# Attention and feed-forward block: w1 conversions four slots later, reciprocal sums applied before the transpose, fewer dummy matmuls

### What does this kernel compute?

```python
h = _layernorm(x)                       # x, ctx: (16, 512, 512)
w = einsum('bhnd,bhmd->bhnm', h, ctx) / sqrt(32)   # 16 heads, |n - m| <= 128
a = einsum('bhnm,bhmd->bhnd', softmax(w), ctx)
x = x + tanh(g_xattn) * a
h = relu(einsum('bsd,hd->bsh', _layernorm(x), w1) + b1)      # w1: (2048, 512)
out = einsum('bsh,dh->bsd', quantize(h, 4, 3), quantize(w2, 4, 3)) + quantize(b2, 5, 10)
x = x + tanh(g_ffn) * quantize(out, 5, 10)
```

### What was edited?

Three things are altered. The w1 conversions start in slot 12 instead of slot 8, and their loads go to a buffer of their own (w1_raw), so that ScalarE no longer waits for the last low parts before it writes hidden values. In the three blocks whose sums come from the matmul with ones, VectorE takes the reciprocal of the whole transposed sums and multiplies the transposed values by it as it copies them out of PSUM, two slots later than the copy was; the four matmuls per block that picked the sums out into rows and the later multiplication by rows are gone, and the addition to x reads the transposed result from PSUM. The dummy matmuls stand in slots 4 to 11 only.

```diff
--- before.py
+++ after.py
@@ -53,7 +53,7 @@
 SELECT_LAG = EXPT_LAG + GRP - 1
 PV_LAG = ST_LAG + 8
 ONES_LAG = PV_LAG + 1
-PICK_AT = HEADS - GRP + ONES_LAG + 2
+RSUM_AT = HEADS - GRP + ONES_LAG + 1
 SPARE = 3 * P
 MAXIMA = slice(512 - P // 2, 512)
 
@@ -75,8 +75,8 @@
 FFN1_RATE, FFN2_RATE = 8, 4
 
 WARM_UP = 24
-FILLED = range(4, 40)
-W1_AT, W1_STEP = 8, 4
+FILLED = range(4, 12)
+W1_AT, W1_STEP = 12, 4
 W2_AT, W2_STEP = FFN_AT - 4, 2
 BULK_AT, BULK_STEP = 16, 8
 
@@ -140,10 +140,6 @@
 
         return [u for n, g, u in unit(t, ONES_LAG, BLOCKS) if sums_on_pe(u)]
 
-    def picks_due(t):
-
-        return [n for n in range(BLOCKS) if t == HEADS * n + PICK_AT and sums_on_pe(GROUPS * n)]
-
     def maxima_due(t, beside_transposed):
 
         return [(n, g, u) for n, g, u in unit(t, NMAXT_LAG, BLOCKS) if sums_on_pe(u) == beside_transposed]
@@ -151,7 +147,7 @@
     T_TILES = [t for t in range(FFN_AT + FFN_SLOTS * HALVES)
                if head(t, ST_LAG, BLOCKS) or ones_due(t) or maxima_due(t, True)]
     S_TILES = [t for t in range(FFN_AT + FFN_SLOTS * HALVES)
-               if head(t, 0, BLOCKS) or picks_due(t) or maxima_due(t, False)]
+               if head(t, 0, BLOCKS) or maxima_due(t, False)]
 
     CLOCK = range(0, FFN_AT + FFN_SLOTS * HALVES + 4)
 
@@ -180,6 +176,7 @@
         packed_q = sb("packed_q", [P, PAIRS, P], F16)
         w1_hi = sb("w1_hi", [P, DC, F], F16)
         w1_lo = sb("w1_lo", [P, DC, F], BF16)
+        w1_raw = sb("w1_raw", [P, W1_STAGES, DC * P], F32)
         w2_q = sb("w2_q", [P, FT, D], F8)
         xt_hi = sb("xt_hi", [P, DC, 2, HALF, P], F16)
         xt_lo = sb("xt_lo", [P, DC, 2, HALF, P], F16)
@@ -189,6 +186,7 @@
         nmax = sb("nmax", [P, 2, P], F16)
         out_t = sb("out_t", [P, GROUPS * P], F32)
         sums_t = sb("sums_t", [P, GROUPS * P], F32)
+        rsum_t = sb("rsum_t", [P, GROUPS * P], F32)
         attn = sb("attn", [P, D], F32)
         y16 = sb("y16", [P, HALF, D], F16)
         y = sb("y", [P, HALF, D], F32)
@@ -250,7 +248,7 @@
         nmax_hi_done, nmax_done, sums_done = sem("nmax_hi_done"), sem("nmax_done"), sem("sums_done")
         nmaxT_done, nmax_rows = sem("nmaxT_done"), sem("nmax_rows")
         st_done, expt_done, sel_done, pv_done = sem("st_done"), sem("expt_done"), sem("sel_done"), sem("pv_done")
-        sums_copied, sums_picked, rsum_done = sem("sums_copied"), sem("sums_picked"), sem("rsum_done")
+        sums_copied, rsum_done = sem("sums_copied"), sem("rsum_done")
         out_copied, outT_done, attn_done, x1_done = sem("out_copied"), sem("outT_done"), sem("attn_done"), sem("x1_done")
 
         stats2_done, aggr2_done, veps2_done = sem("stats2_done"), sem("aggr2_done"), sem("veps2_done")
@@ -316,11 +314,7 @@
 
 
         def w1_stage(f):
-            i = f % W1_STAGES
-            quarter = FT // 4
-            buffer = (hq[:, (i + 1) * quarter:(i + 2) * quarter].rearrange("p f s t -> p (f s t)") if i < 3
-                      else y16[:].rearrange("p t d -> p (t d)"))
-            return buffer.bitcast(F32).rearrange("p (c o) -> p c o", c=DC)
+            return w1_raw[:, f % W1_STAGES].rearrange("p (c o) -> p c o", c=DC)
 
         def w2_stage(k):
             return y[:, k % 2, :]
@@ -556,8 +550,6 @@
                     for f in range(FT):
                         if t == ffn1_done_at(s, f) + 1:
                             act.wait_ge(ffn1_done, s * FT + f + 1)
-                            if s == 0 and f in (FT // 4, FT // 2, 3 * FT // 4):
-                                act.wait_ge(w1_lo_done, 2 * (FT - W1_STAGES + 4 * f // FT))
                             nc.scalar.activation(hq[:, f, s % 2, :], f_bank[(f + 1) % 2][:, 0:HALF * P], ACT.Relu,
                                                  bias=b1_sb[:, f:f + 1], saturate=False).then_inc(hq_done, 1)
                 if t == 12:
@@ -571,7 +563,7 @@
                         for n, h, m in head(t - 1, ST_LAG, BLOCKS):
                             act.wait_ge(st_done, m + 1)
                         if u % GROUPS == 0 and u > 0:
-                            act.wait_ge(sums_picked, u // GROUPS)
+                            act.wait_ge(rsum_done, u // GROUPS)
                         nc.scalar.activation(sums_t[:, u % GROUPS * P:(u % GROUPS + 1) * P], tile[:, SPARE:SPARE + P],
                                              ACT.Copy).then_inc(sums_copied, 1)
                     for n, h, m in head(t - 1, ST_LAG, BLOCKS):
@@ -685,11 +677,17 @@
                     dve.wait_ge(small_in, 64)
                     nc.vector.tensor_copy(b2_q[:], norm2[:, 1, :]).then_inc(b2_ready, 1)
 
-                for n in due(t, OUT_COPY_AT):
+                for n in range(BLOCKS):
+                    if t != HEADS * n + OUT_COPY_AT + (2 if sums_on_pe(GROUPS * n) else 0):
+                        continue
                     dve.wait_ge(pv_done, GROUPS * (n + 1))
                     if n > 0:
                         dve.wait_ge(outT_done, n)
-                    nc.vector.tensor_copy(out_t[:], o_bank[:]).then_inc(out_copied, 1)
+                    if sums_on_pe(GROUPS * n):
+                        dve.wait_ge(rsum_done, n + 1)
+                        nc.vector.tensor_tensor(out_t[:], o_bank[:], rsum_t[:], ALU.mult).then_inc(out_copied, 1)
+                    else:
+                        nc.vector.tensor_copy(out_t[:], o_bank[:]).then_inc(out_copied, 1)
 
                 for n in due(t, STATS2_AT):
                     dve.wait_ge(x1_done, n + 1)
@@ -747,31 +745,39 @@
                     for n, g, u in maxima_due(t, False):
                         dve.wait_ge(nmaxT_done, u + 1)
                         nc.vector.tensor_copy(group_of(queries[ROWS:P, n % QUERIES], g), nmax_broadcast(tile)).then_inc(nmax_rows, 1)
-                    for n in picks_due(t):
-                        dve.wait_ge(sums_picked, n + 1)
+
+                for n in due(t, RSUM_AT):
+                    if sums_on_pe(GROUPS * n):
+                        dve.wait_ge(sums_copied, GROUPS * (n + 1))
                         if n > 0:
-                            dve.wait_ge(attn_done, n)
-                        nc.vector.reciprocal(rsum[:], tile[:, SPARE:SPARE + HEADS]).then_inc(rsum_done, 1)
+                            dve.wait_ge(out_copied, n)
+                        nc.vector.reciprocal(rsum_t[:], sums_t[:]).then_inc(rsum_done, 1)
 
                 if t in range(K_DIRECT):
                     k_even_copy(t, SECOND, kT_done, k_even)
 
                 for n in due(t, ATTN_AT):
                     if not sums_on_pe(GROUPS * n):
-                        dve.wait_ge(attn_done, n)
+                        if GROUPS * n > PE_SUMS:
+                            dve.wait_ge(attn_done, n - PE_SUMS // GROUPS)
                         dve.wait_ge(exp_done, HEADS * (n + 1) - GRP * PE_SUMS)
                         nc.vector.reciprocal(rsum[:], sums[:, n, :]).then_inc(rsum_done, 1)
-                    dve.wait_ge(rsum_done, n + 1)
-                    dve.wait_ge(outT_done, n + 1)
-                    if n > 0:
-                        dve.wait_ge(x1_done, n)
-                    nc.vector.tensor_tensor(by_head(attn[:]), by_head(m_bank[:]),
-                                            rsum[:].unsqueeze(2).broadcast_to([P, HEADS, DH]), ALU.mult).then_inc(attn_done, 1)
+                        dve.wait_ge(rsum_done, n + 1)
+                        dve.wait_ge(outT_done, n + 1)
+                        if GROUPS * n > PE_SUMS:
+                            dve.wait_ge(x1_done, n)
+                        nc.vector.tensor_tensor(by_head(attn[:]), by_head(m_bank[:]),
+                                                rsum[:].unsqueeze(2).broadcast_to([P, HEADS, DH]), ALU.mult).then_inc(attn_done, 1)
                 for n in due(t, X1_AT):
-                    dve.wait_ge(attn_done, n + 1)
                     if n == 0:
                         dve.wait_ge(gates_ready, 1)
-                    nc.vector.scalar_tensor_tensor(out=x1_of(n), in0=attn[:], scalar=tg[:, 0:1], in1=x1_of(n),
+                    if sums_on_pe(GROUPS * n):
+                        dve.wait_ge(outT_done, n + 1)
+                        rows = m_bank[:]
+                    else:
+                        dve.wait_ge(attn_done, n + 1 - PE_SUMS // GROUPS)
+                        rows = attn[:]
+                    nc.vector.scalar_tensor_tensor(out=x1_of(n), in0=rows, scalar=tg[:, 0:1], in1=x1_of(n),
                                                    op0=ALU.mult, op1=ALU.add).then_inc(x1_done, 1)
 
                 for n in range(BLOCKS):
@@ -818,8 +824,10 @@
                         pe.wait_ge(k_packed, n - K_DIRECT + 1)
                     elif kind == "qT":
                         pe.wait_ge(q_packed, n - Q_DIRECT + 1)
+                    elif kind == "out" and sums_on_pe(GROUPS * n):
+                        pe.wait_ge(x1_done, n + 1)
                     elif kind == "out":
-                        pe.wait_ge(attn_done, n + 1)
```

(10 more changed lines are left out.)

### What did one profiled run look like?

The page is one execution under the profiler, slowest core; times in us unless marked ns, Lnnn a source line. Parts: engine busy times, 40 slices in busy tenths (PEclk is TensorE's granted clock), DMA queues, the critical chain, the costliest instruction groups (busy, mean ns, idle before and its releaser), DMA issues.

```text
span 244.6 us, 6748 instructions; the slowest of 8 cores (241.0 to 244.6 us)
## 1 busy us (share of the span) xinstructions
PE 224.2 (92%) x2576; PEld 170.3 (70%) x2576; DVE 148.1 (61%) x461; ACT 156.7 (64%) x428; POOL 89.8 (37%) x143
## 2 busy tenths in 40 slices
PE   6855989988879999999999999999999999999993
PEld 6823555756658888787567888875788886588851
DVE  2494577788785757687998695569757403700022
ACT  3581877766678877987867889887688641133310
POOL 6321496666738954672512222223121110000000
PEclk9996599999997999999999999999999999999999
DMA  4789546652863674237112300000110000110002
GB/s 129 179 146 231 136 126 181 194 146 77 240 189 102 134 207 127 86 100 180 26 43 82 89 9 3 0 3 0 46 47 1 3 0 3 43 43 3 0 3 86
DMA packets 12192, 21.03 MB, mean 86 GB/s; under 512 B 2240, under 2 KB 2240, under 8 KB 12160
## 3 DMA queue, kind: packets, MB, share of 16 engines
q1 hardware_dynamic: 12160, 20.59, 31.1%
HBM read 13.38 MB, written 2.10 MB: 63 GB/s over the span
## 4 chain that ended last, share of the span: by engine, by line
PE 75%; ACT 7%; DMA 6%; DVE 5%; issue 3%; SPq 3%; ACTq 0%; DVEq 0%
PE f_bank L891 32%; PE f_bank L906 10%; PE o_bank L1012 8%; PE t_bank L945 8%; PE s_bank L987 5%; DMA hq<-in_L_ffn_w 5%; PE t_bank L1025 3%; PE m_bank L870 3%; ACT probs_t L584 2%; PE m_bank L846 2%; DMA ctx_sb<-in_ctx 2%; PE f_bank L953 1%; DVE masked L744 1%; ACT queries L588 1%; PE s_bank L972 1%
## 5 line engine op out<-in xcount | busy, mean ns | idle before, releaser
L744 DVE CUSTOM_DVE_ANT_0 masked<-s_bank,mask 128x256 f32<-128x256 f32 (+1 forms) x128 | 61.7, 488 | 28.4 <-PE s_bank L987 26.0
L584 ACT ACTIVATE probs_t<-t_bank 128x256 f32<-128x256 f32 (+1 forms) x128 | 54.8, 435 | 3.8 <-PE t_bank L945 3.3
L479 POOL TENSOR_SCALAR_AFFINE_SELECT probs_t<-probs_t 128x512 f32<-128x512 f32 x48 | 31.1, 665 | 63.5 <-ACT probs_t L584 63.4
L561 ACT ACTIVATE hq<-f_bank,b_sb 128x256 fp8e4<-128x256 f32 x64 | 30.4, 474 | 37.6 <-PE f_bank L891 37.5
L945 PE MATMUL t_bank<-queries,keys 128*128 128x128 f16 x320 | 40.6, 226 | 5.0 <-ACT queries L588 3.7
L987 PE MATMUL s_bank<-keys,queries 96*128 96x256 f16 (+1 forms) x128 | 40.0, 312 | 5.2 <-DVE nmax L744 2.8
L595 ACT ACTIVATE masked<-masked,nbias 128x256 f32<-128x256 f32 (+1 forms) x80 | 44.2, 553 | 0.2 <-DVE nbias L744 0.2
L945 PEld LDWEIGHTS t_bank<-queries,keys 128*128 128x128 f16 x320 | 25.2, 100 | 22.3 <-ACT probs_t L584 11.6
L891 PE MATMUL f_bank<-xt_hi,w_hi 128*128 128x256 f16 x256 | 38.5, 273 | 0.1
L891 PE MATMUL f_bank<-xt_hi,w_lo 128*128 128x256 f16 x256 | 38.4, 272 | 0.0
L891 PE MATMUL f_bank<-xt_lo,w_hi 128*128 128x256 f16 x256 | 38.4, 272 | 0.0
(11 more groups left out here) (103 smaller groups left out, 297.5 us busy)
## 6 DMA issues: line engine op xcount, KB each, us to landing
y<-in_L_ffn_w SPq DMA_DIRECT2D x20, 256.0 KB, 3.0
hq<-in_L_ffn_w SPq DMA_DIRECT2D x12, 256.0 KB, 3.5
x<-in_x SPq DMA_DIRECT2D x8, 256.0 KB, 4.4
ctx_sb<-in_ctx SPq DMA_DIRECT2D x8, 256.0 KB, 3.8
out_y<-y SPq DMA_DIRECT2D x8, 256.0 KB, 2.0
queries<-packed_q SPq DMA_DIRECT2D x14, 128.0 KB, 2.6
keys<-packed_k SPq DMA_DIRECT2D x12, 128.0 KB, 2.6
queries<-packed_q SPq DMA_DIRECT2D x14, 64.0 KB, 2.5
```

Of the source, the lines that this page charges most:

```text
L479: nc.gpsimd.affine_select(out=corner, in_=corner, compare_op=ALU.is_ge, fill=0.0, base=0, pattern=[[0, GRP], [-1 if before else 1, P]], ch ...
L561: nc.scalar.activation(hq[:, f, s % 2, :], f_bank[(f + 1) % 2][:, 0:HALF * P], ACT.Relu, bias=b1_sb[:, f:f + 1], saturate=False).then_inc( ...
L584: nc.scalar.activation(probs_t[:, u % PROBS, h % GRP, 0:width * P], tile[:, 0:width * P], ACT.Exp, scale=SCALE).then_inc(expt_done, 1)
L744: nc.vector.tensor_tensor_reduce(masked[:, m % 3, 0:width * P], tile[:, 0:width * P], mask[:, col:col + width * P], scale, BIG, ALU.add, A ...
```

### What were the times without the change?

| | |
|---|---|
| time, median of 3 runs | 246.28 us (245.73 to 246.52) |
| the profiled execution: time, span of its slowest core | 246.44 us, 244.6 us |
| spans of the 8 cores | 241.0 to 244.6 us |
| mean granted TensorE clock of the cores | 0.970 to 0.993 of full |
| TensorE busy | 224.2 us (92%) |
| ScalarE busy | 156.7 us (64%) |
| VectorE busy | 148.1 us (61%) |
| GpSimd busy | 89.8 us (37%) |
| dummy matmuls of slots 4 to 39 | 36, from 15.6 to 57.4 us, median 379 ns |
| w1 conversions on ScalarE | 16, from 23.9 to 100.8 us, 0.62 us each |

### What was expected?

ScalarE's in-order wait for the first w1 piece was taken to bound the kernel before 25 us, TensorE from 30 us on. 2.1 + 2.0 + 0.3 - 0.9 = 3.5 us off 246.3 gave 242.8 us, range 239.0 to 247.0.

### What happened to the run time?

Run time went up by 5.8%.

| | before | after |
|---|---|---|
| time, median | 246.0 us (245.04 to 246.52, 4 runs) | 260.19 us (259.29 to 260.7, 4 runs) |
| spans of the cores, profiled execution | 241.0 to 244.6 us | 255.7 to 258.7 us |
| mean granted TensorE clock of the cores | 0.970 to 0.993 | 0.941 to 0.960 |
| TensorE busy, slowest core | 224.2 us (92%) | 224.2 us (87%) |
| VectorE busy, slowest core | 148.1 us (61%) | 155.7 us (60%) |

The change makes the kernel slower by a factor of 1.0577 (95% interval 1.0541 to 1.0612), 14.2 us.

The account below looks back on a forecast made before the run.

Parts of the forecast that it names:

- VectorE's total stays about equal: VectorE in the blocks' division: the copy becomes the multiplication, the reciprocal replaces the later one, so its total hardly changes.
- 0.3 us of gain for removing the picking matmuls: Three blocks lose 0.79 us of picking matmuls, but the transpose waits for reciprocal and multiplication; only 0.3 us counted in all.
- TensorE's 2.13 us of idleness come back: Ahead of 25 us: w1 conversions four slots later let ScalarE take the exponentials first, saving TensorE's 2.13 us wait.
- the later w1 pieces would cost the feed-forward part nothing: Feed-forward part: the last w1 piece is ready some two slots before TensorE needs it, so nothing new is paid.
- 2.0 us from shorter slots: Dummies leave 28 slots; four slots took 5.04 us with them, 4.56 without; seven steps give 3.4 us, 2 counted.
- 0.9 us for one more fall of the clock: Real work alone does not always hold the clock at 1.0; 0.9 us taken off for one more short drop.
- The rival named: Without dummies, slowest core's half-rate stretches grow some 15 us between 25 and 60 us; ends at 249 us; slower 0.16.

### Why was the prediction wrong?

A time of 242.8 us (239.0 to 247.0) was forecast, 3.5 us less than before; the kernel took 260.19 us, 14.2 us more, outside the range and on the other side.

**The main cause.** VectorE now takes the reciprocal of all 128x512 transposed sums, where it took that of 16 columns. One such instruction lasts 3.35 us against 0.25 us, and it stands in front of the transpose of the values in three blocks. TensorE waits 12.1 us for the multiplied values, and the clock falls behind these waits. With a copy of 0.42 us in place of the reciprocal and nothing else altered the kernel took 247.06 us; with this part of the change alone it took 261.74 us; with all but this part, 246.13 us.

**The step that failed.** The prediction said that VectorE's total stays about equal, "the reciprocal takes the place of the later one", and counted 0.3 us of gain for removing the picking matmuls. That prices the wide reciprocal like the other 128x512 operations, at some 0.7 us. Measured, VectorE was busy 155.7 us on the slowest core, where it had been 148.1 us. The prediction did see that the transpose would stand behind this reciprocal; what it had wrong is the length of that wait. The trace before did hold a warning that was not read: the narrow reciprocal took 254 ns on 16 columns, while a pass over 128x512 takes 692 ns for 32 times as many. With the length measured after the change, the reciprocal costs (3348 - 254) / 496 = 6.2 ns for each further column; the multiplication takes 692 / 512 = 1.35 ns a column with everything in it. Widening it 32 times was the cost to ask about first. The Trainium skill, in "VectorE: DVE Perf Modes", section "First, the fixed hardware budget", puts reciprocal down as an iterative divide with a repeat count of 8. The Trainium skill, in "Trainium Kernel Development and Optimization", section "NeuronCore Architecture", gives 0.96 GHz for VectorE. An estimate from these two figures, one clock for each repeat, is 8.3 ns a column and 4.3 us for 512. The trace agrees in kind, not in size: it has 3.35 us.

**How 14.2 us come about.** The kernel with the copy is 13.1 us faster (260.19 less 247.06). Of that 8.6 us is the length of TensorE's three waits, which fell from 12.1 to 3.5 us, and about 4.5 us remains. With the first two waits filled by dummy matmuls 3.6 us came back (1.5 to 5.6 us), and the matmuls behind both waits ran in 0.79 us instead of 1.44; on two of the four cores read, the clock fell one group later instead. So time at half clock is shown to be part of the remainder; whether it is all of it the interval leaves open, and the third wait was not filled. The kernel with the copy was 0.9 us above the one with all but this part (247.06 and 246.13 us). That difference, for which a gain of 0.3 us had been forecast, is within the uncertainty of the two ratios (1.0013 to 1.0092 and 0.9994 to 1.0063), so what the shifted order costs by itself stays open.

**The w1 conversions.** Forecast: TensorE's 2.13 us of idleness come back. With the move alone the kernel gained 0.6% (ratio 0.9941, 0.9911 to 0.997), 1.5 us (0.7 to 2.2 us): the mechanism was right, and the forecast size lies at the upper end of what the interval allows. Two things stand against a gain of the full 2.13 us. That wait was as long on three of the eight cores only, 2.1 to 2.8 us, and at most 1.2 us on the others. And the next wait came forward, that for the copied rows of keys, 0.9 to 2.1 us on every core where before two of eight had it. The prediction also said that the later w1 pieces would cost the feed-forward part nothing: no core of the kernel after shows TensorE waiting for one.

**The dummy matmuls.** Forecast: 2.0 us from shorter slots, less 0.9 us for one more fall of the clock. With the cut alone the time was the same within the measurement (ratio 1.0028, 0.9993 to 1.0063), so the 1.1 us were not there. The 2.0 us were read wrongly: the prediction took the 0.48 us between two steps of four slots, 5.04 and 4.56 us, for the price of the dummies. Without the dummies the first of these steps took 4.82 us and the second again 4.56 us; the rest of the difference is work on VectorE at the end of a block, which only the first step holds. The saving and its loss can be seen on the cores of the kernel with the w1 move and the cut. From the first matmul of the sums to the first of the feed-forward part, a core whose clock held took 28.4 to 73.7 us, 45.3 us; the slowest, with the clock at 0.88, 0.50 and 0.77 between 24 and 42 us, took 30.6 to 77.9 us, 47.3 us. Five of the eight cores took 45.2 to 45.5 us, three took 47.0 to 47.3 us; before, all took 46.0 to 46.4 us. The stretch did get shorter, by about 1 us instead of 2, and the time is that of the slowest core, which gave back 2 us. With the cut alone it was the same: four cores at 45.3 to 45.5 us and four at 47.1 to 48.6 us. The w1 move seems to have gained 1.5 us with the dummies and nothing without them (1.0028 both ways, each uncertain by 0.35%). The clock holding behind the wait for the keys with the dummies would explain that, but this link is read from the stretches of a few cores, and no run isolates it.

**The rival named.** The prediction's way to the other side was a half-rate clock without the dummies, ending at 249 us. It existed and cost about 2 us on the cores that it met (47.3 against 45.3 us); it was not what made the result.

### What carries over to other kernels?

Before an operation is moved to where its operand is wider, price it by the element from the rows that have it, not by what other operations of that shape cost; a reciprocal over 512 columns cost five times a multiplication. A division belongs on the smallest form of its operand: here 16 columns in rows, at the price of four small matmuls that take 0.79 us together, were cheaper than 512 columns transposed. A wait on a path where TensorE has nothing else to do can cost more than its own length: here the matmuls behind a wait of 4.1 us ran at half clock. Dummy matmuls inside the wait kept the clock up; dummies in the slots around the first wait did not.

### What did the runs show of the hardware?

- VectorE's reciprocal, 128x512 float32 in SBUF: 3.35 us. 128x16 from SBUF or PSUM: 0.25 us. A copy of 128x512 in the same place: 0.42 us, and a multiplication with one operand in PSUM: 0.69 us.
- After waits of up to 4.2 us, three of them 12.1 us together, the 24 matmuls that took 0.79 us took 1.44 us, at half clock (1.2 GHz). With 16 dummy matmuls of 128x512 inside the wait they took 0.79 us. The Trainium skill, "TensorE: Matmul & The Clock Gate", section "What's actually happening", says that the throttled state is the default and that activity releases it; both runs agree with that.
- Removing 28 dummy matmuls of 379 ns each by the profile shortened the stretch around them by about 1 us where the clock held, so little of their time was on the path.
